# Mixing rows fetched by indirect transfers, sums of squares and low parts on VectorE, coefficients made tile by tile

## The chip, the cores and the metric

One core of a Trainium2 chip runs the whole layer as one program. The metric is the device time of one execution in microseconds (us); lower is better. Each time comes from a run on the chip; the profile is of one further execution of the same kernel.

## What is computed

The input is `x` of 4 batches, 512 tokens and 256 channels. Cut to what matters:

```python
xn = layernorm(x)
# gated linear recurrence
i, f, g = xn @ Wi.T, xn @ Wf.T, xn @ Wg.T
gate = sigmoid(f); v = silu(i) * (1 - gate)
o[t] = gate[t] * o[t-1] + v[t]                       # along the tokens of a batch
o = o * rsqrt(mean(o*o) + eps) * gnorm * g * sigmoid(g)
rec = o @ Wo.T
# routed experts that share one basis
probs = softmax(xn @ w_router)                       # 128 experts
topk_p, topk_idx = top_k(probs, 4)
topk_w = topk_p / (sum(topk_p) + eps)
basis = silu(xn @ w_gate) * (xn @ w_up)              # 8 rows of 128 per token
mix = p / (sum_k p + eps),  p = a0**2 + a1**2        # 128 experts x 8
mixed[t, e] = sum_k mix[topk_idx[t, e], k] * basis[t, k]
routed[t] = sum_e topk_w * expert_scale * (mixed @ w_down)
shared = (silu(xn @ sg) * (xn @ su)) @ sd
out = x + rec + routed + shared
```

Both kernels use that the four experts of a token only mix eight rows, so eight coefficients per token, `coef[t, k] = sum_e weight[t, e] * mix[idx[t, e], k]`, are all that is needed of them.

## The kernel before

The four batches run one after the other, each as four tiles of 128 tokens. Products of the projections are made in three parts (high times high, high times low, low times high), so each weight and each activation exists as a high and a low part. All weights stay in SBUF after a first load. The order of work on every engine is written out by hand, and semaphores hold the engines together; nothing is scheduled by a tool.

**TensorE** (lines 892 to 960) is the engine with most work. In a batch it runs the recurrence's three projections (`recurrence`, L719), the shared expert's two (`shared`, L719), then for every tile two `unit`s (L797: 24 products of 512 columns for one half of `gate` and `up`), and projections to the output (`project_channels`, `project_mixed`, L726). Between them lie small pieces: `transposes` of the next batch's normalised input (L734), `router` (L742), `chosen_transpose` (L806) and `coef_sums` (L812), `square_sums` (L820) and `mix_transpose` (L825). The banks of PSUM are few, so a projection into `wide[0]` or `wide[1]` waits until ScalarE or VectorE has read what lay there: `shared(b, 0, 0)` waits for `si_ready`, `shared(b, 0, 1)` for `shaact_ready`.

**ScalarE** applies the functions and makes high parts. In batches 1 to 3 its order is: the exponentials of the logits (L366) and the tanh of the forget gate (L371), a table load, `inputs`, `outgate`, `square` (L375, L379, L383) for each half d, `take_chosenT` (L387), and `gated_high`, `shared_act` (L391, L395) for each half.

**VectorE** finds the eight largest logits (`find`, L521), marks them (`mark`, L529), runs the recurrence (`recur`, `gate`: L537, L541, L547), and makes `chosen` (L553), the coefficients (`coefs`, L564 to L569), and per tile and half a product `basis` (L576) and four accumulating steps of `mix` (L589, L592). It also makes the moments of the next batch (`stats`, L488 to L495), `mean_square` (L597), `mixed_low` (L601), and the last sums (`residual`, `finish`: L610, L617). Batch 0 has its own order: there `stats(1)` stands ahead of the recurrence.

**GpSimd** issues the loads of the routed and the down weights (L300, L311) and the accumulating loads of their low parts (L303, L316). In each batch it makes `sumsq` (L319) and the low parts `gated_lo` and `sha_l` (L292), then `rpow` and `rscale` (L327, L329), and normalises the next batch (`normalise`: L285, L288). **SyncE** issues the loads of `x` and the other weights and stores the output.

The mixing coefficients before: `chosen` holds a token's exponentials where an expert is among its four and zero elsewhere; TensorE transposes it, ScalarE copies it (`chosenT`), TensorE multiplies it by `mixw`, the table of 128 experts by 8 with a column of ones, and VectorE divides.

Three waits of TensorE matter below: `unit(b, j, u)` waits until function and product of the tile before are read (`act_ready[u]`, `basis_ready[u]`), `project_mixed(b, j)` for `mixedTlo_ready`, and `transposes(b, h)` for the normalised tiles, `xn_ready`.

## Time and profile before

| | us |
|---|---|
| median of 3 runs | 212.83 (212.46 to 215.01) |
| the profiled execution, its own time | 212.73 |
| its span, first to last instruction | 210.9 |
| TensorE busy in the span | 204.7 |
| VectorE busy | 146.0 |
| ScalarE busy | 91.4 |
| GpSimd busy | 57.9 |

The profiled execution's time is 1.8 us longer than its span. Instruction times are counted from the span's start. Instructions of one engine overlap a little in the records, so a step is read from start to start.

### The profile page before, as it was taken

What the parts mean: (1) busy time and instruction counts of PE and PEld (TensorE: products, weight loads), DVE (VectorE), ACT (ScalarE), POOL (GpSimd) and SP (SyncE); (2) the same over time, 40 slices, a digit from 0 to 9 for tenths busy, and PEclk for the clock granted to TensorE, in tenths of its full rate; (3) what the DMA queues carried; (4) which work ended last, traced back from release to release, by engine and by line L of the source; (5) the groups of instructions that cost most, each with busy time, mean ns of one, the idle gap of its engine ahead of it and who ended that gap; (6) DMA issues with size and microseconds to landing.
All of it is one profiled execution on the core that took longest, in us unless ns stands there. A gap on an engine that the chain in (4) does not pass through costs nothing.

```text
span 210.9 us, 3141 instructions
## 1 busy us (share of the span) xinstructions
PE 204.7 (97%) x1127; PEld 174.7 (83%) x1127; DVE 146.0 (69%) x387; ACT 91.4 (43%) x177; POOL 57.9 (27%) x62
## 2 busy tenths in 40 slices
PE   7999989999999999999999999999999999999994
PEld 7899778788897878888898778888899778888883
DVE  2777779779585937678677756687688563666764
ACT  2579973233249453116129654213417773221120
POOL 1631276660000083490000065192000038020000
PEclk9999999999999999999999999999999999999999
DMA  4999991000000200000001020000001000000001
GB/s 127 375 410 240 169 165 36 3 25 2 25 28 25 78 23 3 0 0 25 28 9 41 0 99 5 0 2 25 27 1 50 2 0 3 0 2 25 3 25 50
DMA packets 7040, 11.36 MB, mean 54 GB/s; under 512 B 1008, under 2 KB 5232, under 8 KB 7024
## 3 DMA queue, kind: packets, MB, share of 16 engines
q0 software_dynamic: 1440, 5.51, 10.9%
q1 hardware_dynamic: 5008, 5.51, 7.6%
q10 hardware_dynamic: 576, 0.14, 0.4%
q8 instruction: 9, 0.15, 0.3%
q14 instruction: 7, 0.06, 0.1%
HBM read 9.05 MB, written 2.10 MB: 53 GB/s over the span
## 4 chain that ended last, share of the span: by engine, by line
PE 72%; ACT 11%; DVE 9%; issue 3%; DMA 3%; SPq 1%; DVEq 0%
PE gate_ps L797 20%; PE up_ps L797 19%; PE proj L726 9%; PE wide L719 9%; DMA rec_st<-rec_w 3%; PE wide L742 3%; ACT L375 2%; DVE mixed L592 2%; PE up_ps L726 2%; PE aux L812 2%; DVE si L537 2%; DVE state L541 2%; ACT si L375 1%; PE wide L734 1%; ACT th L371 1%
## 5 line engine op out<-in xcount | busy, mean ns | idle before, releaser
L405 ACT ACTIVATE act<-gate_ps 128x512 f32<-128x512 f32 x32 | 19.1, 598 | 76.7 <-PE gate_ps L797 76.7
L592 DVE SCALAR_TENSOR_TENSOR mixed<-basis,coef,mixed 128x128 f32<-128x128 f32 x112 | 41.4, 370 | 4.0
L576 DVE TENSOR_TENSOR basis<-act,up_ps 128x512 f32<-128x512 f32 x32 | 22.0, 688 | 26.7 <-ACT act L405 26.7
L319 POOL TENSOR_TENSOR state<-state 128x512 f32<-128x512 f32 x4 | 5.1, 1276 | 86.1 <-ACT state L383 86.1
L797 PE MATMUL gate_ps<-rou_hi,xT_hi 128*128 128x512 f32 x64 | 26.6, 416 | 0.0
L797 PE MATMUL gate_ps<-rou_hi,xT_lo 128*128 128x512 f32 x64 | 25.3, 396 | 0.0
L797 PE MATMUL up_ps<-rou_hi,xT_hi 128*128 128x512 f32 x64 | 25.3, 395 | 0.0
L797 PE MATMUL up_ps<-rou_hi,xT_lo 128*128 128x512 f32 x64 | 25.2, 394 | 0.0
L797 PE MATMUL up_ps<-rou_lo,xT_hi 128*128 128x512 f32 x64 | 25.2, 394 | 0.0
L797 PE MATMUL gate_ps<-rou_lo,xT_hi 128*128 128x512 f32 x64 | 25.1, 392 | 0.0
L719 PE MATMUL wide<-xT_hi,rec_hi 128*128 128x512 f32 (+1 forms) x40 | 15.7, 391 | 0.0
L288 POOL TENSOR_SCALAR xn<-x_sb,mv,rstd 128x256 f32<-128x256 f32 x12 | 15.2, 1280 | 0.6 <-POOL rstd L285 0.6
L719 PE MATMUL wide<-xT_hi,rec_lo 128*128 128x512 f32 (+1 forms) x40 | 15.4, 384 | 0.0
L719 PE MATMUL wide<-xT_lo,rec_hi 128*128 128x512 f32 (+1 forms) x40 | 15.3, 383 | 0.0
L797 PEld LDWEIGHTS gate_ps<-rou_hi,xT_lo 128*128 128x128 f32 x64 | 12.1, 189 | 2.8
L797 PEld LDWEIGHTS up_ps<-rou_hi,xT_lo 128*128 128x128 f32 x64 | 12.0, 188 | 2.8
L797 PEld LDWEIGHTS up_ps<-rou_hi,xT_hi 128*128 128x128 f32 x64 | 12.0, 188 | 2.8
L797 PEld LDWEIGHTS up_ps<-rou_lo,xT_hi 128*128 128x128 f32 x64 | 12.0, 188 | 2.8
L797 PEld LDWEIGHTS gate_ps<-rou_hi,xT_hi 128*128 128x128 f32 x64 | 12.1, 189 | 2.6
L797 PEld LDWEIGHTS gate_ps<-rou_lo,xT_hi 128*128 128x128 f32 x64 | 12.1, 189 | 1.7
L719 PE MATMUL wide<-xT_hi,sha_hi 128*128 128x512 f32 x30 | 12.5, 415 | 0.5 <-ACT sha_act L395 0.5
L719 PE MATMUL wide<-xT_hi,sha_lo 128*128 128x512 f32 x30 | 11.8, 394 | 0.0
(185 smaller groups left out, 464.2 us busy)
## 6 DMA issues: line engine op xcount, KB each, us to landing
rou_hi<-routed_w POOLq DMA_DIRECT2D x4, 512.0 KB, 6.4
rou_lo<-routed_w POOLq DMA_DIRECT2D x4, 512.0 KB, 7.0
out<-out_sb SPq DMA_DIRECT2D x16, 128.0 KB, 1.7
x_sb<-x SPq DMA_DIRECT2D x3, 512.0 KB, 3.6
rec_st<-rec_w SPq DMA_DIRECT2D x3, 256.0 KB, 5.6
down_hi<-down_w POOLq DMA_DIRECT2D x1, 640.0 KB, 8.1
down_lo<-down_w POOLq DMA_DIRECT2D x1, 640.0 KB, 6.2
x_sb<-x SPq DMA_DIRECT2D x2, 256.0 KB, 3.9
```

The lines of the kernel that those rows point to most:

```text
L288: nc.gpsimd.tensor_scalar(xn[:, j], x_sb[b % 2][:, j], mv[:, j, 0:1], rstd[:, j:j + 1], ALU.subtract, ALU.mult).then_inc(xn_ready, 1)
L319: nc.gpsimd.tensor_tensor(sumsq, state2[:, 0], state2[:, 1], ALU.add).then_inc(sumsq_ready, 1)
L375: nc.scalar.activation(si[:, d], input_ps[b][d][:], ACT.Silu).then_inc(si_ready, 1)
L405: nc.scalar.activation(act[u][:], gate_ps[u][:], ACT.Silu).then_inc(act_ready[u], 1)
L537: nc.vector.scalar_tensor_tensor(inflow[:, d], th[:, d], -1.0, si[:, d], ALU.add, ALU.mult).then_inc(inflow_ready, 1)
L541: nc.vector.tensor_tensor_scan(state[:, d], decay[:, d], inflow[:, d], 0.0, ALU.mult, ALU.add).then_inc(state_ready, 1)
L576: nc.vector.tensor_tensor(basis[u][:], act[u][:], up_ps[u][:], ALU.mult).then_inc(basis_ready[u], 1)
L592: nc.vector.scalar_tensor_tensor(m[:], basis[u][:, k * P:(k + 1) * P], c, m[:], ALU.mult, ALU.add).then_inc(mix_steps, 1)
L719: last = nc.tensor.matmul(ps, a, c, start=(n == 0), stop=(n == len(terms) - 1))
L726: last = nc.tensor.matmul(ps, a, c, start=(start and n == 0), stop=(stop and n == len(terms) - 1))
L742: last = nc.tensor.matmul(router_ps[b][:, j * NE:(j + 1) * NE], xT[:, k, j * P:(j + 1) * P], router_sb[:, k], start=(k == 0), stop=(k == K ...
L797: last = nc.tensor.matmul(ps[:], part[:, k, s], r[:, w, k], start=(k == 0 and n == 0 and r is rou_hi), stop=(k == KC - 1 and n == 1 and r ...
```

## The change

Transfers and table. The table `mixw` (128 experts by 8) is stored to HBM once, by SyncE. For each tile GpSimd issues four indirect transfers, one for each of a token's four experts, which bring for each of the 128 tokens the table's row of 8 numbers into `picked`. The experts' numbers come from `max_index` on VectorE in place of the marking. The four shares of a token come from four exponentials (`top_exps`, ScalarE) and small VectorE steps (`shares`). The eight coefficients are made tile by tile (`coefs(b, j)`: one product, one sum). `chosen`, its four transposes, its copy and the four products by `mixw` are gone in each batch.

Low parts. `sumsq`, `gated_lo` and `sha_l` move from GpSimd to VectorE in all batches.

Batch 0. VectorE makes two of the four negated copies `rou_lo` in place of ScalarE, and makes `stats(1)` after `mean_square(0)` and the low parts. The first load of `rec_w` goes ahead of the second half of `x`, `half_norm(0)` and `rec_low(0)` go ahead of the second half's statistics, `high(0, 0)` goes ahead of `rec_high(1)`, and GpSimd issues all four loads of the routed weights ahead of `half_rstd(1)`. `transposes` waits tile by tile.

```diff
+            sp.dma_start(rec_st[:, 0], rec_w[0]).then_inc(rec_loaded[0], 16)
             sp.dma_start(x_sb[0][:, HT:], x_v[0][:, HT:]).then_inc(x_loaded[0], 16)
-            for w in range(3):
+            for w in range(1, 3):
                 sp.dma_start(rec_st[:, w], rec_w[w]).then_inc(rec_loaded[w], 16)
             sp.dma_start(sha_st[:], shared_w).then_inc(sha_loaded, 16)
             sp.dma_start(x_sb[1][:], x_v[1]).then_inc(x_loaded[1], 16)
+            sp.wait_ge(mixw_steps, 6)
+            sp.dma_start(table, mixw[:]).then_inc(table_stored, 16)
...
+            def pick(b, j):
+                pool.wait_ge(rank_ready, b * NT + j + 1)
+                for e in range(TOPK):
+                    nc.gpsimd.indirect_dma_start(picked[:, j, e], None, table,
+                                                 bass.IndirectOffsetOnAxis(rank8[:, j, e:e + 1], 0)).then_inc(picked_loaded[j], 16)
...
             half_rstd(0)
-            rou_round(0)
-            rou_round(1)
+            for w in range(2 * NU):
+                rou_round(w)
             half_rstd(1)
-            rou_round(2)
-            rou_round(3)
             nc.gpsimd.dma_start(down_hi[:], down_w).then_inc(downhi_loaded, 16)
-            for w in range(2 * NU):
+            for w in range(2):
                 pool.wait_ge(rouneg_ready, w + 1)
                 rou_rest(w)
+            pool.wait_ge(table_stored, 16)
+            pick(0, 0)
+            for w in range(2, 2 * NU):
+                pool.wait_ge(rouneg2_ready, w - 1)
+                rou_rest(w)
+            pick(0, 1)
             pool.wait_ge(downneg_ready, 1)
             nc.gpsimd.dma_start(down_lo[:], down_w, accum_op=ALU.add).then_inc(downlo_loaded, 16)
+            pick(0, 2)
+            pick(0, 3)
             for b in range(NB):
-                pool.wait_ge(state2_ready, b * DC + DC)
-                nc.gpsimd.tensor_tensor(sumsq, state2[:, 0], state2[:, 1], ALU.add).then_inc(sumsq_ready, 1)
-                for d in range(DC):
-                    pool.wait_ge(gatedhi_ready, b * DC + d + 1)
-                    low_part(gated_lo[:, d], gated[:, d], gated_hi[:, d], gatedlo_ready)
-                for d in range(DC):
-                    pool.wait_ge(shah_ready, b * DC + d + 1)
-                    low_part(sha_l[:, d], sha[:, d], sha_h[:, d], shal_ready)
                 pool.wait_ge(meansq_ready, b + 1)
                 nc.gpsimd.tensor_tensor(rpow[:], meansq[:], neghalf[:], ALU.pow).then_inc(rpow_ready, 1)
                 wait_apart(pool, rpow_ready, b + 1)
                 nc.gpsimd.tensor_scalar(rscale[:], rpow[:], -0.5, 0.0, ALU.mult, ALU.add).then_inc(rscale_ready, 1)
                 if b < LAST:
                     normalise(b + 1)
+                    for j in range(NT):
+                        pick(b + 1, j)
...
+            def top_exps(b):
+                sc.wait_ge(shifted_ready, b + 1)
+                nc.scalar.activation(topexp[:], shifted[:], ACT.Exp).then_inc(topexp_ready, 1)
...
                     rec_high(0)
+                    high(0, 0)
                     rec_high(1)
-                    high(0, 0)
                     rec_high(2)
...
-                    rou_negate(2)
-                    rou_negate(3)
+                    top_exps(0)
                     for d in range(DC):
                         inputs(0, d)
                         outgate(0, d)
                     for d in range(DC):
                         shared_act(0, d)
+                    for d in range(DC):
+                        square(0, d)
+                    for d in range(DC):
+                        gated_high(0, d)
                     sc.wait_ge(downhi_loaded, 16)
                     nc.scalar.activation(down_lo[:], down_hi[:].bitcast(fp32), ACT.Copy, scale=-1.0).then_inc(downneg_ready, 1)
-                    take_chosenT(0)
-                    for d in range(DC):
-                        square(0, d)
-                    for d in range(DC):
-                        gated_high(0, d)
                 else:
                     for d in range(DC):
                         for j in range(d * HT, (d + 1) * HT):
                             exps(b, j)
                         forget(b, d)
-                    for d in range(DC):
-                        inputs(b, d)
-                        outgate(b, d)
-                        square(b, d)
-                    take_chosenT(b)
...
+            def rou_negate(w):
+                dve.wait_ge(rouhi_loaded[w], 16)
+                nc.vector.tensor_scalar(rou_lo[:, w], rou_hi[:, w].bitcast(fp32), -1.0, None, ALU.mult).then_inc(rouneg2_ready, 1)
...
+            def rank(b):
                 for j in range(NT):
-                    nc.vector.match_replace(marked[:, j], keys[:, j], logits[:, j], MARK).then_inc(marked_ready, 1)
+                    nc.vector.max_index(rank8[:, j], top8[:, j], logits[:, j]).then_inc(rank_ready, 1)
+                nc.vector.tensor_tensor(shifted[:], top8[:, :, 0:TOPK], top8[:, :, 0:1].to_broadcast([P, NT, TOPK]),
+                                        ALU.subtract).then_inc(shifted_ready, 1)
...
+            def shares(b):
+                dve.wait_ge(topexp_ready, b + 1)
+                nc.vector.reduce_sum(topsum[:], topexp[:], axis=AX.X).then_inc(topsum_ready, 1)
+                dve.wait_ge(topsum_ready, b + 1)
+                dve.wait_ge(exp_ready, b * NT + NT)
+                nc.vector.scalar_tensor_tensor(den[:], expsum[:], FFN_EPS, topsum[:], ALU.mult, ALU.add).then_inc(den_ready, 1)
                 dve.wait_ge(den_ready, b + 1)
                 nc.vector.reciprocal(deninv[:], den[:]).then_inc(deninv_ready, 1)
                 dve.wait_ge(deninv_ready, b + 1)
-                nc.vector.tensor_tensor(coef[:], sums[:, :, 0:NK],
-                                        deninv[:].rearrange("p (j o) -> p j o", o=1).to_broadcast([P, NT, NK]),
-                                        ALU.mult).then_inc(coef_ready, 1)
+                nc.vector.tensor_tensor(share[:], topexp[:], deninv[:].rearrange("p (j o) -> p j o", o=1).to_broadcast([P, NT, TOPK]),
+                                        ALU.mult).then_inc(share_ready, 1)
+
+            def coefs(b, j):
+                dve.wait_ge(picked_loaded[j], 16 * TOPK * (b + 1))
+                dve.wait_ge(share_ready, b + 1)
+                nc.vector.tensor_tensor(weighed[:, j], picked[:, j],
+                                        share[:, j].rearrange("p (e o) -> p e o", o=1).to_broadcast([P, TOPK, NK]),
+                                        ALU.mult).then_inc(weighed_ready, 1)
+                dve.wait_ge(weighed_ready, coefs_at(b, j + 1))
+                nc.vector.reduce_sum(coef[:, j], weighed[:, j].rearrange("p e k -> p k e"), axis=AX.X).then_inc(coef_ready, 1)
...
             tile_stats(0, slice(0, HT))
             moments(0, slice(0, HT))
+            half_norm(0)
+            rec_low(0)
             dve.wait_ge(x_loaded[0], 16)
             tile_stats(0, slice(HT, NT))
-            half_norm(0)
-            rec_low(0)
             moments(0, slice(HT, NT))
...
                 if b == 0:
-                    choose(0)
-                    stats(1)
+                    shares(0)
+                    for w in range(2, 2 * NU):
+                        rou_negate(w)
                     recur(0, 0)
                     recur(0, 1)
                     gate(0, 0)
                     gate(0, 1)
-                    coefs(0)
+                    coefs(0, 0)
                     shared_mul(0, 0)
                     shared_mul(0, 1)
-                    basis_mul(0, 0, 0)
+                    sum_squares(0)
                 else:
                     recur(b, 0)
-                    choose(b)
                     gate(b, 0)
                     recur(b, 1)
                     gate(b, 1)
                     shared_mul(b, 0)
-                    coefs(b)
+                    shares(b)
+                    gated_low(b, 0)
+                    gated_low(b, 1)
                     shared_mul(b, 1)
+                    sum_squares(b)
+                    coefs(b, 0)
                 if 0 < b < LAST:
                     stats(b + 1)
                 mix(b, 0, 0)
                 mix(b, 0, 1)
                 mean_square(b)
+                if b == 0:
+                    for d in range(DC):
+                        gated_low(0, d)
+                for d in range(DC):
+                    shared_low(b, d)
+                if b == 0:
+                    stats(1)
+                coefs(b, 1)
                 mix(b, 1, 0)
                 mixed_low(b, 0)
...
-                for k in range(KC):
-                    for t in range(HT):
+                for t in range(HT):
+                    pe.wait_ge(xn_ready, b * NT + h * HT + t + 1)
+                    for k in range(KC):
                         c = (k * HT + t) * P
...
                     recurrence(b, 2, 1, whole, outgate_ready)
-                    chosen_transpose(b)
                     pe.wait_ge(si_ready, b * DC + 2)
                     shared(b, 0, 0)
                     pe.wait_ge(gs_ready, b * DC + 2)
                     shared(b, 1, 0)
-                    coef_sums(b)
                     pe.wait_ge(shaact_ready, b * DC + 1)
```

## Rows read from the trace of the kernel before

**Rows 1.** The page: busy us of each engine, share of the span, instructions.
```profile
PE 204.7 (97%) x1127; PEld 174.7 (83%) x1127; DVE 146.0 (69%) x387; ACT 91.4 (43%) x177; POOL 57.9 (27%) x62
```

**Rows 2.** The chain in order of time, batch 1: start us, us, what.
```profile
66.02 1.28 ACT L375
...
73.84 0.49 ACT chosenT L387
...
95.25 0.87 PE wide L734 x8
```

**Rows 3.** Timeline, TensorE, batch 1: start us, us, engine, line, operation, tiles.
```profile
70.86 0.60 PE L806 MATMUL aux<-ident,chosen 128*128 128x128 f32 x4
71.22 0.48 PE L719 MATMUL wide<-xT_hi,sha_hi 128*128 128x512 f32 x1
...
73.85 0.39 PE L719 MATMUL wide<-xT_hi,sha_lo 128*128 128x512 f32 x1
...
75.38 0.50 PE L719 MATMUL wide<-xT_hi,sha_hi 128*128 128x512 f32 x1
```

**Rows 4.** Timeline, ScalarE, batch 1.
```profile
70.54 0.58 ACT L375 ACTIVATE si<-wide 128x512 f32<-128x512 f32 x1
...
74.74 0.59 ACT L395 ACTIVATE sha_act<-wide 128x512 f32<-128x512 f32 x1
```

**Rows 5.** Timeline, TensorE, head: the first products that read `xT_lo`.
```profile
9.75 0.51 PE L767 MATMUL wide<-xT_lo,rec_hi 128*128 128x256 f32 x2
```

**Rows 6.** Groups of instructions, by form: busy us, mean ns | idle before, releaser.
```profile
L303 POOL DMA_DIRECT2D rou_lo<-routed_w x4 | 3.5, 865 | 8.0 <-ACT rou_lo L353 7.9
...
L300 POOL DMA_DIRECT2D rou_hi<-routed_w x4 | 2.5, 622 | 0.0
...
L515 DVE TENSOR_TENSOR rec_lo<-rec_st,rec_hi 128x512 fp32r<-128x512 f32 x3 | 2.0, 687 | 0.3 <-ACT rec_hi L362 0.3
...
L329 POOL TENSOR_SCALAR rscale<-rpow 128x4 f32<-128x4 f32 x4 | 0.8, 195 | 0.8 <-POOL rpow L327 0.8
```

**Rows 7.** Timeline, VectorE, batch 0.
```profile
18.19 0.28 DVE L529 MATCH_REPLACE8 marked<-keys,logits 128x132 f32<-128x132 f32 x1
...
20.46 1.40 DVE L488 BATCH_NORM_STATS2 bn<-x_sb 128x6 f32<-128x256 f32 x4
...
22.75 0.17 DVE L495 TENSOR_SCALAR vareps<-mv 128x4 f32<-128x4 f32 x1
...
33.84 2.04 DVE L592 SCALAR_TENSOR_TENSOR mixed<-basis,coef,mixed 128x128 f32<-128x128 f32 x3
...
37.94 0.15 DVE L597 TENSOR_SCALAR meansq<-aux 128x4 f32<-128x4 f32 x1
...
39.41 1.13 DVE L592 SCALAR_TENSOR_TENSOR mixed<-basis,coef,mixed 128x128 f32<-128x128 f32 x3
```

**Rows 8.** Timeline, TensorE, batch 0.
```profile
31.45 0.40 PE L797 MATMUL gate_ps<-rou_hi,xT_hi 128*128 128x512 f32 x1
...
42.59 0.28 PE L726 MATMUL proj<-down_hi,mixedT_hi 128*128 128x256 f32 x1
...
45.84 1.04 PE L734 MATMUL wide<-ident,xn 128*128 128x128 f32 x8
```

**Rows 9.** Timeline, GpSimd, batches 0 and 1.
```profile
20.89 1.79 POOL L303 DMA_DIRECT2D rou_lo<-routed_w x2 [4.37 <-ACT rou_lo L353]
...
40.86 5.00 POOL L288 TENSOR_SCALAR xn<-x_sb,mv,rstd 128x256 f32<-128x256 f32 x4 [0.22 <-POOL rstd L285]
...
89.28 5.12 POOL L288 TENSOR_SCALAR xn<-x_sb,mv,rstd 128x256 f32<-128x256 f32 x4 [0.21 <-POOL rstd L285]
```

**Rows 10.** The accumulating loads of line 303: issue to landing.
```profile
DMA to landing us min/median/max: 5.8/7.0/7.9
```

**Rows 11.** Timeline, VectorE, batch 1.
```profile
63.40 0.28 DVE L529 MATCH_REPLACE8 marked<-keys,logits 128x132 f32<-128x132 f32 x1
...
86.44 0.15 DVE L597 TENSOR_SCALAR meansq<-aux 128x4 f32<-128x4 f32 x1
```

More of the change, by code:

```diff
@@ L80, in layer_kernel @@
         escaled = sb("escaled", [P, 1])
-        mixw = sb("mixw", [P, NK + 1])
+        mixw = sb("mixw", [P, NK])
+        table = nc.dram_tensor("mix_table", [NE, NK], fp32, kind="Internal").ap()
         ones = sb("ones", [P, 1])
@@ L101, in layer_kernel @@
         expsum = sb("expsum", [P, NT])
-        chosen = sb("chosen", [P, NT, NE])
-        chosenT = sb("chosenT", [P, T])
         den = sb("den", [P, NT])
@@ L652, in _ @@
             find(0)
-            mark(0)
+            rank(0)
             dve.wait_ge(small_loaded[2], 16)
@@ L688, in _ @@
                 finish(b, 0)
+                coefs(b, 2)
                 mix(b, 2, 0)
@@ L696, in _ @@
                 finish(b, 1)
+                coefs(b, 3)
                 mix(b, 3, 0)
@@ L709, in _ @@
                     finish(b, 3)
-                    mark(b + 1)
+                    rank(b + 1)
                 else:
```

113 lines of the change are left out of this document (51 added, 62 removed).

## The prediction, made before the changed kernel was run

> **What bounds the kernel now.** I read the page first: TensorE is busy 204.7 of 210.9 us, so at first sight all that counts is what TensorE no longer has to do [rows 1]. The chain of waits corrects this. In batches 1 to 3 it leaves TensorE after the forget gate and runs through ScalarE and VectorE for some nine microseconds, from the table load on; it comes back at `coef_sums`; the table load and the copy `chosenT` are on it [rows 2]. The timeline of the two engines shows why. The four transposes of `chosen` start at 70.86, and `shared(b, 0, 0)` at 71.22, just when ScalarE is done with the second `si` (70.54 + 0.58 = 71.12), for which it waits too. `coef_sums` occupies TensorE until 75.38, and `shared(b, 0, 1)` starts there, at the end of `sha_act` (74.74 + 0.59 = 75.33) [rows 3, 4]. The pieces taken away lie in waits that stay. Batches 2 and 3 repeat this at a distance of 49.3 us.
>
> **The sum is made against the profiled execution:** 212.7 us, span 210.9 and 1.8 around it; the median of the runs is 212.8, so what is said of the one holds for the other.
>
> **Head.** TensorE's third pair of products needs `xT_lo` and starts at 9.75, when `low(0, 0)` is done [rows 5]. The new order starts `half_norm(0)` at about 6.0 rather than 6.7, but puts `rec_low(0)` (0.69), the second half's statistics (0.75) and moments (0.5) ahead of `low(0, 0)`: 6.0 + 0.7 + 0.7 + 0.75 + 0.5 = 8.7. TensorE starts earlier and then waits for `xT_lo` as before. I take 0.3 us saved, between 0 (second half of `x` lands late, as its load is now third) and 0.5. It is no term of its own: it moves the start of the batch 0 chain below.
>
> **Price of one gather on GpSimd, g.** No indirect transfer is in this trace. Below, it can't cost less than issuing a plain load, 0.62; an accumulating one is 0.87 [rows 6]. Above, reading the row numbers could cost as much as a pass over 256 columns, 1.25 (a quarter of the 5.00 of `xn`) [rows 9], so 0.87 + 1.25 = 2.1. It handles 128 short rows one by one, so it is nearest to the accumulating form, plus a tiny GpSimd step of 0.20 [rows 6]: g = 1.05. Sixteen per batch are 16.8 us of GpSimd, which loses five passes per batch.
>
> **Batches 1 to 3.** Removed from the path: the copy `chosenT`, 0.49 on the chain [rows 2]. Added to it: `top_exps`, a ScalarE step of 16 elements that stands ahead of the table load at 66.02, on which all later steps hang [rows 2]; the short steps here cost 0.2, between 0.1 and 0.4. `sha_act` then ends at 75.33 + 0.2 - 0.49 = 75.05, and `shared(b, 0, 1)` starts 0.3 earlier; `shared(b, 0, 0)` starts 0.1 to 0.2 later. Removing 0.36 us of transposes gives nothing, since `si` is awaited. So 0.3 saved per batch (0.1 to 0.4), 0.9 in all.
>
> VectorE's new work: five passes of 0.69 [rows 6], `shares` (four small steps in place of three), four `coefs` of two small steps (0.45 with the wait between, at 0.2 a step as GpSimd's smallest shows [rows 6]), and `chosen` gone. I laid it out step by step. In batch 1 `shared_mul(b, 1)` ends at 78.8, `sum_squares` 79.4, `coefs(b, 0)` 79.9, `stats` 82.0, then `basis` and mixing to 84.2, the second half to 86.3 and `mean_square` at 86.3, where it is now (86.44) [rows 11]. The two `shared_low` and `coefs(b, 1)` then put `mixed_low(b, 0)` at 90.7; TensorE wants it at 91.6. So these are hidden by TensorE's units, with 0.9 us to spare; without that cover they would cost up to 1.4 + 0.45 per batch. GpSimd: the gathers begin when `rank` gives tile 0, as `mark` does at 63.40, and 16 × 1.05 end at 80.5; `rpow` follows `mean_square` at 86.6 as now, behind them in the queue. `xn` ends at 89.28 + 5.12 = 94.4 and the transposes start at 95.25 [rows 2, 9]. So there is nothing to pay while 63.7 + 16g stays under 86.6 + 0.6, or g under 1.45. The gathered rows are awaited at 79.5, long after. SyncE's table store stands ahead of the first output store, 25 us too early to matter.
>
> **Batch 0** is where the change costs. GpSimd's new queue: the number of tile 0 comes at 18.2 (18.19 + 0.28 - 0.3 of head) [rows 7]; `pick(0, 0)` takes 4g, to 22.4, and the accumulating loads 2 and 3 stand behind it and go out until 24.2, where they went from 20.89 to 22.68 [rows 9]. The copies they need are VectorE's by 22.0 (two of about 0.7). The landing takes 7.0 (5.8 to 7.9) [rows 10], so the last is there at 23.3 + 7.0 = 30.2 (29 to 31.2). Queued behind the gather's landing on VectorE are `coefs(0, 0)`, reached at 27.5, then `shared_mul`, `sum_squares` and the first `basis` (30.3); a landing as slow as a big load's (22.4 + 7.9 = 30.3) would bring that `basis` to 33.1, and TensorE wants it at 33.8. TensorE, without its table products, and with ScalarE freed of two copies of 1.0, could start `unit(0, 0, 1)` at 28.3; it starts at 30.2, still 1.2 ahead of 31.45, and ends at 33.0, the 1.2 ahead kept [rows 8].
>
> VectorE then: function 0.6, `basis` 0.7, four steps 1.45, so `mean_square` at 35.9, 2.0 ahead of 37.94 [rows 7]. Behind it now stand four low parts (2.6 start to start) and `stats(1)`, which took 20.46 to 22.92 = 2.45 [rows 7] in a place where nothing waited for it: moments at 40.9. Then `coefs(0, 1)` 0.45, `basis` and four steps 2.15, `mixed_low(0, 0)` 0.3: 43.9. TensorE arrives at `project_mixed(0, 0)` at 41.0, waits 2.9, and starts at 43.9 in place of 42.59 [rows 8]. Next is late: the transposes start at 45.84 + 1.3 = 47.1 [rows 8]. GpSimd: loads and gathers end at 18.2 + 4g + 1.75 + 4g + 0.85 + 8g = 20.8 + 16g = 37.6; `rpow` and `rscale` 1.4, to 39.0; it waits for the moments until 40.9, then `rstd` 1.2 and `xn` 5.1: 47.2, tile by tile in time for TensorE. By gathers alone `xn` is there at 28.5 + 16g, so they begin to set the end at g = 1.2. Batch 0 costs 1.3 us, the saved head in it; it could be 0 if the early landing of 29.0 and shorter steps fall together.
>
> A rule weighed against this. In batch 0 three mixing steps took 2.04 beside GpSimd's low parts and 1.13 when those were over [rows 7], so taking these from GpSimd frees VectorE, and I count mixing there at its undisturbed length. The Trainium skill, "SBUF — State Buffer", section "SBUF: two separate sides", says VectorE and GpSimd share a port pair that one holds for a whole instruction, and warns that GpSimd can't write its descriptors while VectorE runs a fast one-source pass; the first half agrees with that row. By its second half the gathers would be held behind VectorE's one-source passes (the page tells of a transfer of about 0.62 us alone and 3.1 beside such a pass). By that figure an estimate is g = 3.1 for each gather so hit, and if all were, the sum would be far over 217.
>
> **Rivals.**
> - Gathers dear on GpSimd (the slower side). GpSimd's queue ends too late for `rpow` and `xn`. It decides from g = 1.2 in batch 0 and 1.45 in batches 1 and 2, and passes 2% at 1.45. At g = 1.6: batch 0 28.5 + 25.6 = 54.1 against 47.6, 6.5 more on top of 1.3; batches 1 and 2, 63.7 + 25.6 = 89.3 against 87.2, 2.1 each: 212.7 + 7.8 + 4.2 - 0.9 = 223.8. For it: 64 transfers of an unseen kind, and 2.1 as upper end. Against: the plain forms cost 0.62 and 0.87.
> - The gathers held by VectorE's one-source passes, the page's rule made a mechanism: the decays and first mixing steps are the only such passes there beside them; if six passes each delay a gather by some 0.6 us (under the 0.69 of a two-source pass [rows 6], as for an estimate from above), that is 3.6 per batch. It is hidden in batches 1 and 2 (80.5 + 3.6 is under 87.2); in batch 0 `xn` comes at 28.5 + 16.8 + 3.6 = 48.9 against 47.6: 213.1 + 1.3 = 214.4.
> - TensorE's removed work comes out whole: per batch 0.36 and 1.3 (75.38 against 74.08, where the last product's slot ends), three times 5.0; batch 0 3.1 (its second table step and the wait); head 0.3: 204.3. For it: TensorE is busy 97%. Against: it waits for `si` and `sha_act` at just these places [rows 3, 4], and VectorE stands in the way in batch 0.
> - VectorE isn't late in batch 0: 212.7 - 0.9 - 0.3 = 211.5.
>
> **How the numbers follow.** Forecast 213.1 = 212.7 + 1.3 - 0.9, chance 0.50. Dear gathers 0.24, of which 0.21 pass 217. Held gathers 0.07 (214.4), VectorE in time 0.13 (211.5), the whole gain 0.06 (204.3). Two per cent, about what a measurement of this kernel can tell, is 4.3 us. Faster 0.06, same 0.73, slower 0.21. The range reaches from 211.0 (0.4 saved per batch, 0.5 at the head, batch 0 at 0) to 220.0 (g = 1.53); it leaves out the whole gain and the dearest gathers, about 0.18.
>
> **What would show it.** Right: `si` and `sha_act` end ScalarE's part ahead of TensorE's projections in batches 1 to 3, with TensorE idle 0.4 and 0.9 there; batches 48.9 to 49.1 us apart; a gather's start-to-start 0.9 to 1.2 on GpSimd; in batch 0 a wait of about 3 us ahead of `project_mixed(0, 0)` for `mixedT_lo`, and transposes at about 47.1. Wrong: GpSimd without a pause from the first gather to `rpow`; TensorE waiting for `xn`; batches under 48 us apart; `rou_lo` landed by 28.

## The result, and the profile after

The changed kernel takes 217.32 us (median of 4 runs, 217.09 to 217.88) against 212.91 for the kernel before in the same comparison (4 runs, 212.46 to 215.01): a ratio of 1.020, 95% interval 1.015 to 1.026. The forecast of 213.1 is 4.2 us low; the stated range of 211.0 to 220.0 holds the time. The profiled execution took 217.09, span 215.3.

The page of the changed kernel, engines first, as in [rows 1], then the slices of TensorE and of its clock, and one group of instructions:

```profile
PE 201.6 (94%) x1079; PEld 169.5 (79%) x1079; DVE 161.1 (75%) x438; ACT 88.4 (41%) x175; POOL 100.4 (47%) x106
...
PE   7899929969999989999999989999999989999993
...
PEclk9999996999999999999999999999999999999998
...
L309 POOL DMA_INDIRECT picked<-mix_table,rank x64 | 66.6, 1041 | 76.6 <-DVE rank L544 55.1
```

TensorE lost 3.1 us of work, and the kernel got longer. One slice, the sixth, has a 2 for TensorE, and the next a clock of 6 tenths: 27 to 38 us, batch 0. The transposes that begin the next batch say how much lies there (TensorE's part of the chain of waits: start, us, what):

```profile
50.50 0.87 PE wide L778 x8
...
99.53 0.87 PE wide L778 x8
```

They stood at 46.01 before, by the same view, and at 95.25 in batch 1 [rows 2]: 4.5 us lost in batch 0, and 49.03 instead of 49.24 from there to the next, 0.2 gained. Batch 2 repeats it (148.59, so 49.06 against 49.25). 4.5 - 0.4, and 0.3 lost after the last transposes, are the 4.4 between the spans. The 0.3 is a gain of 0.14 up to the last `act` (58.94 us behind the transposes against 59.08) and a loss of 0.45 behind it. That loss isn't the change's: from this `act` to the end it takes 7.8 us here, and 7.3 before and in experiment 1, where the same instructions stand there.

GpSimd in batch 0, timeline (start, us, engine, line, operation, tiles, in brackets the idle time before it and what ended it; compare [rows 9]):

```profile
19.43 1.08 POOL L309 DMA_INDIRECT picked<-mix_table,rank  x1 [3.20 <-DMA mix_table<-mixw]
20.82 1.07 POOL L309 DMA_INDIRECT picked<-mix_table,rank  x1 [0.30 <-issue]
22.20 0.94 POOL L309 DMA_INDIRECT picked<-mix_table,rank  x1 [0.30 <-issue]
23.44 0.94 POOL L309 DMA_INDIRECT picked<-mix_table,rank  x1 [0.30 <-issue]
24.39 1.93 POOL L316 DMA_DIRECT2D rou_lo<-routed_w  x2
...
41.97 0.94 POOL L309 DMA_INDIRECT picked<-mix_table,rank  x1 [0.30 <-issue]
42.94 1.06 POOL L338 TENSOR_TENSOR rpow<-meansq,neghalf 128x4 f32<-128x4 f32 x1
...
45.62 4.95 POOL L298 TENSOR_SCALAR xn<-x_sb,mv,rstd 128x256 f32<-128x256 f32 x4 [0.21 <-POOL rstd L295]
```

The chain of waits has the two transfers that count here (start, us, what; of the pair of loads at 24.39 it is the second):

```profile
13.60 5.56 DMA mix_table<-mixw
25.00 7.36 DMA rou_lo<-routed_w
```

The first gather waits for the table's store. A gather shows 0.94 to 1.1 us, but there are 0.30 more before the next. There is no pause from the first gather to `rpow`: 23.5 us, of which the three accumulating loads take some 2.9, so 1.29 us for each of 16 gathers.

TensorE in the same stretch, timeline, and below it a table of stretches whose last three columns are the granted clock, the DMA engines' share and their GB/s (compare [rows 8]):

```profile
32.49 0.47 PE L841 MATMUL gate_ps<-rou_hi,xT_hi 128*128 128x512 f32 x1 [4.08 <-DMA rou_lo<-routed_w]
...
35.32 0.63 PE L841 MATMUL up_ps<-rou_hi,xT_lo 128*128 128x512 f32 x1
```

The table (stretch, us, then busy us and instructions of TensorE, its weight loads, VectorE, ScalarE and GpSimd):

```profile
28.40:32.40 4.00, 0.01 (x1) 0.00 (x0) 2.68 (x6) 1.74 (x4) 3.38 (x4) 1.00 0.94 180
32.80:36.20 3.40, 3.40 (x10) 2.62 (x9) 0.00 (x0) 0.00 (x0) 2.76 (x3) 0.50 0.94 160
36.40:40.00 3.60, 3.60 (x21) 3.06 (x21) 2.52 (x7) 0.60 (x1) 2.69 (x4) 1.00 0.20 31
```

After four idle microseconds TensorE has a granted clock of 0.50, 1.2 instead of 2.4 GHz, for 3.4 us: ten products where a like stretch holds about fifteen (15 in the 3.4 us before the gap), and their records 0.43 us apart instead of 0.23. From 32.49 the twelve products last until 36.90, 4.4 us instead of 2.8.

VectorE, timeline (compare [rows 7]):

```profile
39.49 0.15 DVE L630 TENSOR_SCALAR meansq<-aux 128x4 f32<-128x4 f32 x1
39.56 1.28 DVE L573 TENSOR_TENSOR gated_lo<-decay,gated_hi 128x512 fp32r<-128x512 f32 x2
40.77 1.28 DVE L578 TENSOR_TENSOR sha_l<-sha_act,sha_h 128x512 fp32r<-128x512 f32 x2
41.97 1.40 DVE L501 BATCH_NORM_STATS2 bn<-x_sb 128x6 f32<-128x256 f32 x4
...
46.62 0.28 DVE L634 TENSOR_TENSOR mixedT_lo<-aux,mixedT_hi 128x128 fp32r<-128x128 f32 x1
```

`project_mixed(0, 0)` starts at 46.96 instead of 42.59 [rows 8]. In batch 0, then, two paths end together. One is the loads' landing, then the half clock, then VectorE's backlog, with `project_mixed`'s products at its end, and it brings TensorE to its transposes at 50.50. The other is GpSimd's queue, whose last `xn` is done at 50.57. The experiments take the links apart.

### The profile page after: what moved, and what is told of

It is laid out like the page before. It is cut to its first block, busy times and chain, and to the rows that moved or that the text cites. A ratio compares the mean times of both kernels' runs of the same rounds, so it can differ in the third digit from the quotient of the medians.

```text
span 215.3 us, 3163 instructions
## 1 busy us (share of the span) xinstructions
PE 201.6 (94%) x1079; PEld 169.5 (79%) x1079; DVE 161.1 (75%) x438; ACT 88.4 (41%) x175; POOL 100.4 (47%) x106
## 4 chain that ended last, share of the span: by engine, by line
PE 65%; DVE 14%; ACT 8%; DMA 7%; POOL 2%; issue 2%; DVEq 0%; POOLq 0%
PE gate_ps L841 20%; PE up_ps L841 19%; PE proj L770 9%; PE wide L763 8%; DVE state L558 3%; DMA rou_lo<-routed_w 3%; DMA mix_table<-mixw 3%; PE wide L786 2%; PE up_ps L770 2%; DVE si L554 2%; POOL picked L309 2%; ACT L392 2%; DVE mixed L625 2%; ACT state L400 2%; ACT si L392 2%
## 5 line engine op out<-in xcount | busy, mean ns | idle before, releaser
L309 POOL DMA_INDIRECT picked<-mix_table,rank x64 | 66.6, 1041 | 76.6 <-DVE rank L544 55.1
L625 DVE SCALAR_TENSOR_TENSOR mixed<-basis,coef,mixed 128x128 f32<-128x128 f32 x112 | 40.5, 361 | 4.0
L841 PE MATMUL gate_ps<-rou_hi,xT_lo 128*128 128x512 f32 x64 | 25.9, 404 | 0.0
L841 PE MATMUL up_ps<-rou_hi,xT_lo 128*128 128x512 f32 x64 | 25.8, 404 | 0.0
L841 PE MATMUL gate_ps<-rou_lo,xT_hi 128*128 128x512 f32 x64 | 25.6, 400 | 0.0
```

The lines of the kernel that those rows point to most:

```text
L309: nc.gpsimd.indirect_dma_start(picked[:, j, e], None, table, bass.IndirectOffsetOnAxis(rank8[:, j, e:e + 1], 0)).then_inc(picked_loaded[j] ...
L625: nc.vector.scalar_tensor_tensor(m[:], basis[u][:, k * P:(k + 1) * P], c, m[:], ALU.mult, ALU.add).then_inc(mix_steps, 1)
L841: last = nc.tensor.matmul(ps[:], part[:, k, s], r[:, w, k], start=(k == 0 and n == 0 and r is rou_hi), stop=(k == KC - 1 and n == 1 and r ...
```

## Experiments

All ratios are against the kernel before, measured beside each.

**1. Are the gathers of batch 0 the cause?** Twelve of the 64 are left out, all in batch 0, so its mixing weights are incomplete; all else is computed. The wait for the rows is counted down with them, and `picked` is set to zero once at the start.

```diff
-                for e in range(TOPK):
+                for e in range(1 if b == 0 else TOPK):
```

> The changed kernel with one gather per tile in batch 0 in place of four (12 of 64 gathers left out, so batch 0's coefficients hold one expert's share each; the rest is computed in full). Theory: batch 0's 4.4 us come from GpSimd's queue, so with 15 us less in it the loads 2 and 3 go out at about 21 rather than 24.4, land by 29, TensorE's unit(0,0,1) starts at about 29 with no 4 us idle and no stretch at the lower clock, VectorE's backlog then brings mixed_low(0,0) at 42 to 43 (42.6 before), xn(1) by 46.5: 212.2 to 213.2 us. Rival A, VectorE's backlog (low parts and stats(1) behind mean_square) is the cost: its length is not touched, so 216 to 217. Rival B, only the late table store: also 216.

Measured: 213.12, ratio 1.002 (0.999 to 1.006), span 210.5, granted clock 1.00. Its TensorE, timeline:

```profile
29.42 0.47 PE L843 MATMUL gate_ps<-rou_hi,xT_hi 128*128 128x512 f32 x1 [0.95 <-DMA rou_lo<-routed_w]
...
45.64 1.04 PE L780 MATMUL wide<-ident,xn 128*128 128x128 f32 x8
```

The whole loss is gone, and the clock doesn't fall after an idle 0.95 us. It is the time GpSimd spends on them: the low parts stay on VectorE here, and the second load lands after 7.27 us instead of 7.36, so it isn't the twelve transfers' traffic either.

VectorE's backlog is here too: TensorE waits 1.76 us for `mixedT_lo`. But it starts `project_mixed(0, 0)` at 42.26, ahead of the 42.59 before. With the loads in time the backlog costs nothing, since TensorE came to `unit(0, 0, 1)` at 29.42, 2.0 us earlier than before.

The ten executions say something of the clock. Seven have a mean granted clock of 0.998 to 1.00 and took 212.2 to 213.5 us, three have 0.992 and took 214.4 to 215.0. Half clock for 3.4 us, as seen above, would bring the mean to 0.992 (1.7 of 214 us, an estimate). So the clock very probably falls in these three, and costs about 1.9 us; none of them was profiled.

**2. The landing alone.** The accumulating loads 2 and 3 go ahead of the gathers.

```diff
-            pool.wait_ge(table_stored, 16)
-            pick(0, 0)
             for w in range(2, 2 * NU):
                 pool.wait_ge(rouneg2_ready, w - 1)
                 rou_rest(w)
+            pool.wait_ge(table_stored, 16)
+            pick(0, 0)
             pick(0, 1)
```

> The changed kernel with the accumulating loads 2 and 3 issued ahead of the table wait and the first four gathers, one edit in GpSimd's order. Theory: TensorE's idle 4.1 us ahead of unit(0,0,1) and the low clock vanish (start at about 28.5), but all sixteen gathers now start behind the loads, at about 23 rather than 19.4, so GpSimd ends them at 44.6 in place of 42.9 and xn(1) at 52.3 in place of 50.6: 218 to 219 us, slower than the changed kernel although its largest wait is gone. Rival, the late landing is the cost by itself: 213 to 214.

Measured: 221.39, ratio 1.038 (1.035 to 1.041), worse than expected by over 2 us. The unit starts at 29.86 with 1.14 us idle, at full clock; but the gathers now start at 23.46 and end at 45.34. VectorE waits 3.58 us for the first tile's rows, which makes `mixedT_lo` late. GpSimd's last row of batch 0, and what TensorE does:

```profile
48.14 4.98 POOL L298 TENSOR_SCALAR xn<-x_sb,mv,rstd 128x256 f32<-128x256 f32 x4 [0.22 <-POOL rstd L295]
```

```profile
44.31 0.39 PE L770 MATMUL proj<-down_hi,mixedT_hi 128*128 128x256 f32 x1 [2.44 <-DVE mixedT_lo L634]
...
45.33 0.63 PE L841 MATMUL up_ps<-rou_hi,xT_hi 128*128 128x512 f32 x1
...
50.63 0.44 PE L778 MATMUL wide<-ident,xn 128*128 128x128 f32 x2 [0.71 <-POOL xn L298]
51.83 0.63 PE L778 MATMUL wide<-ident,xn 128*128 128x128 f32 x2 [0.76 <-POOL xn L298]
```

The clock falls twice. Behind the 2.44 us without work the products stand 0.43 us apart from 45.3 to 48.3. TensorE then waits for `xn` tile by tile, and they stand 0.43 us apart again until 58.4 (mean granted clock 0.60 from 54 to 60). The expectation had the queue's lateness and not what follows it.

**3. The backlog alone.** `stats(1)` goes back to where VectorE has time.

```diff
                         rou_negate(w)
+                    stats(1)
                     recur(0, 0)
...
-                if b == 0:
-                    stats(1)
                 coefs(b, 1)
```

> The changed kernel with stats(1) back ahead of the recurrence, as before. Theory: GpSimd is free only at 42.9 and xn(1) is ready at 50.6 whatever VectorE does, so mixed_low(0,0) comes 2 us earlier and TensorE waits for xn(1) in its place: 216.6 to 217.6. Rival A, VectorE's backlog sets the end: 2 us saved, 215.2.

Measured: 217.75, ratio 1.022 (1.019 to 1.024). `mixedT_lo` came at 45.61 instead of 46.62, and nothing was gained, since TensorE waits for `xn` in its place:

```profile
51.84 0.44 PE L777 MATMUL wide<-ident,xn 128*128 128x128 f32 x2 [0.82 <-POOL xn L298]
```

In this profile TensorE was also idle longer ahead of `unit(0, 0, 1)`, 4.93 us instead of 4.08, so what the backlog is worth alone isn't seen here; that moving it doesn't help is.

**4. Landing and queue together.** As in 2, and `pick(0, 3)` stands behind `normalise(1)`, so that four gathers are no longer ahead of `rpow`.

```diff
             pick(0, 2)
-            pick(0, 3)
...
                     normalise(b + 1)
+                    if b == 0:
+                        pick(0, 3)
```

> As the kernel with the loads first, and the four gathers of batch 0's last tile moved behind the normalising of batch 1. Theory (the three chains end together, so all must be shortened): gathers of three tiles end at 39.5, before the moments of batch 1; xn(1) by 46.5; no idle ahead of unit(0,0,1): 212.2 to 213.2 us. Rival A: 216 or more, since VectorE's order is that of the changed kernel. Rival, a wait for the last tile's rows takes its place: TensorE or VectorE waits at coefs(0,3), 214 to 216.

Measured: 214.51, ratio 1.009 (1.006 to 1.011), clock 1.00 in the profiled execution and four more, 0.992 in the two longest (215.6 and 215.7). Two thirds of the loss are gone, but it is 1.3 above the expected. VectorE, timeline:

```profile
30.27 0.19 DVE L602 TENSOR_TENSOR weighed<-picked,share 128x32 f32<-128x32 f32 x1 [3.46 <-DMA picked<-mix_table,rank]
...
43.78 0.28 DVE L635 TENSOR_TENSOR mixedT_lo<-aux,mixedT_hi 128x128 fp32r<-128x128 f32 x1
```

The first tile's rows, now fetched behind the loads, hold `coefs(0, 0)` for 3.46 us, and its successors with it. In the three orders tried (the changed kernel's, 2 and 4) whatever stands first on GpSimd in batch 0 makes another consumer late.

**5. Half the gathers.** As in 1, with two per tile; eight of the 64 are left out in batch 0.

> The changed kernel with two gathers per tile instead of four in batch 0, 8 of the 64 left out (the mixing weights of batch 0 are therefore incomplete; everything else is computed). Theory of the queue with its second effect: GpSimd is free of its picks 8 x 1.25 = 10 us earlier, well before mean_square, but the accumulating loads behind pick(0,0) still come 1.25 us later than with one gather, so the unit (0,0,1) waits one to two us and VectorE's backlog stands: 213.2 to 214.5. Theory of the end of the queue alone: nothing is left to gain below the point where GpSimd is no longer last, so the same as with one gather per tile, 212.8 to 213.3. Theory of a cost per gather wherever it stands: half way between 213.1 and 217.3, so 214.8 to 215.6.

Measured: 215.76 in five executions (213.99 to 215.82), ratio 1.014 (1.013 to 1.016); the profiled one took 217.56. No theory's band holds it well; the third, 214.8 to 215.6, is nearest, and for a reason it doesn't name. GpSimd and TensorE, timelines:

```profile
22.41 1.93 POOL L316 DMA_DIRECT2D rou_lo<-routed_w  x2
...
40.17 1.42 POOL L339 TENSOR_TENSOR rpow<-meansq,neghalf 128x4 f32<-128x4 f32 x1 [4.84 <-DVE meansq L631]
```

```profile
32.43 0.77 PE L843 MATMUL gate_ps<-rou_hi,xT_hi 128*128 128x512 f32 x1 [4.04 <-DMA rou_lo<-routed_w]
```

The queue was free 4.8 us before it was needed, so it isn't what costs 2.6 us against experiment 1. The loads left 1.2 us later than there (22.41 against 21.22). In this execution the landing was longer too (9.28 us against 7.27), TensorE started 3.0 us later, and the half clock was back, for some 6.4 us. That is more than the other five show, and why the landing took so long stays open. Those five have mean granted clocks of 0.989 to 0.992, and 0.997 in the shortest, 213.99, where seven of experiment 1's ten have 0.998 to 1.00. So in four of them part of the clock is lost too, with GpSimd's queue very probably out of the way as in the profile. The late landing with its clock is then enough to lose some of the 4.4 us. By experiment 2 the late queue is enough too, with the loads in time: it reaches TensorE by `picked` and by `xn`.

**6. Can the table come earlier?** Its store goes out from ScalarE's queue.

```diff
-            sp.wait_ge(mixw_steps, 6)
-            sp.dma_start(table, mixw[:]).then_inc(table_stored, 16)
...
                     rou_negate(0)
+                    sc.wait_ge(mixw_steps, 6)
+                    nc.scalar.dma_start(table, mixw[:]).then_inc(table_stored, 16)
                     rou_negate(1)
```

> The changed kernel with the store of the table issued from ScalarE's queue instead of SyncE's, at about the same time (14 us). Theory that the 5.6 us to its landing come from the transfers ahead of it in SyncE's queue: it lands within 3 us, the first gather starts with the ranks at 17.9 instead of 19.4, all three chains of batch 0 come up to 1.5 us earlier: 215.6 to 216.6. Theory that they come from DMA engines kept busy by the routed weights whatever the queue: it lands at 19 us again, 217.0 to 217.6.

Measured: 218.01, ratio 1.026 (1.023 to 1.029), above both bands. Issue to landing was 4.8 us instead of 5.6, so most of it isn't SyncE's queue. In the changed kernel the DMA engines are busy without a pause from 12 to 20 us, mostly with the routed weights; that these make the small store slow fits, and wasn't tried. GpSimd and VectorE, timelines:

```profile
18.93 1.55 POOL L307 DMA_INDIRECT picked<-mix_table,rank  x1 [2.52 <-DVE rank L544]
20.79 1.10 POOL L307 DMA_INDIRECT picked<-mix_table,rank  x1 [0.31 <-issue]
```

```profile
18.79 0.75 DVE L550 TENSOR_SCALAR decay<-th 128x512 f32<-128x512 f32 x2
```

The view names `rank`, but the first gather waits only for tile 0's numbers, there at 18.0. What it waited for was the table, issued at 13.8 and landed 4.8 us later. It started 0.5 us earlier than in the changed kernel, took 1.55 us instead of 1.08, and the second started at 20.79 as before (20.82). So the loads went out at 24.39 as in the changed kernel, and an earlier table was in effect not tested.

**7. The head alone** on the kernel before: the order of the first loads, of the rounding and the first statistics, and transposes that wait tile by tile.

> The kernel before with the changed kernel's head alone (order of the first loads, of ScalarE's rounding and of the transposes); router, mixing and low parts as before. Theory: in the changed kernel the first 128x512 product begins 0.4 us earlier and nothing else of the head counts, so 212.3 to 213.0, a ratio of 0.996 to 1.000. Rival (the new head is itself part of the loss in batch 0, by later loads of the routed weights): above 213.5.

Measured: 212.31 (11 runs) against 212.65 (15 runs), ratio 0.998 (0.997 to 0.999): 0.3 us, the head's share.

**8. Batch 0 as before, the change from batch 1 on**: the new head, coefficients by TensorE and low parts on GpSimd in batch 0; gathers, VectorE's low parts and `coefs` tile by tile in batches 1 to 3.

```diff
-                pool.wait_ge(state2_ready, b * DC + DC)
...
+                if b == 0:
+                    pool.wait_ge(state2_ready, b * DC + DC)
...
                 if b < LAST:
                     normalise(b + 1)
+                    if b == 0:
+                        pool.wait_ge(table_stored, 16)
+                    for j in range(NT):
+                        pick(b + 1, j)
```

> Batch 0 as in the kernel before (marking, transposes, table products, low parts on GpSimd, stats(1) early), with the new head; gathers and low parts on VectorE from batch 1 on. Theory: all of the loss is batch 0, so this gives back the 4.5 and keeps 0.2 per batch and 0.4 of the head: 211.4 to 212.2 us. Rival, gathers and VectorE's low parts cost in every batch: 214 or more.

Measured: 211.22, ratio 0.991 (0.988 to 0.993), a little under the expected. The batches are 48.8 us apart, 0.4 under those before. That the change loses in batch 0 and gains a little in the others is thus seen from both sides.

**9. Why so little in the others?** ScalarE stands between TensorE's projections. ScalarE in batch 1 of the changed kernel, timeline:

```profile
70.46 0.21 ACT L384 ACTIVATE topexp<-shifted 128x16 f32<-128x16 f32 x1
...
74.66 0.64 ACT L400 ACTIVATE state<-state 128x512 f32<-128x512 f32 x1 [1.29 <-DVE state L558]
75.20 0.58 ACT L392 ACTIVATE si<-wide 128x512 f32<-128x512 f32 x1
...
78.92 0.58 ACT L408 ACTIVATE sha_act<-wide 128x512 f32<-128x512 f32 x1
```

The second `si` stands behind `square(1, 0)`, which waits for VectorE's scan, though its own input is ready. In four kernels ScalarE does first what TensorE awaits: the changed one (shown), the one before (there `take_chosenT` stays, behind `square(b, 0)`), that of 8 and that of 4:

```diff
+                        if d == 1:
+                            top_exps(b)
                         forget(b, d)
-                    top_exps(b)
                     inputs(b, 0)
                     outgate(b, 0)
-                    square(b, 0)
                     inputs(b, 1)
                     outgate(b, 1)
-                    square(b, 1)
-                    for d in range(DC):
-                        gated_high(b, d)
-                        shared_act(b, d)
+                    square(b, 0)
+                    shared_act(b, 0)
+                    square(b, 1)
+                    gated_high(b, 0)
+                    gated_high(b, 1)
+                    shared_act(b, 1)
```

> The changed kernel with ScalarE's order in batches 1 to 3 altered alone: top_exps ahead of the second tanh, both inputs and outgate ahead of square(b, 0), shared_act(b, 0) ahead of square(b, 1). Theory: the removed TensorE work (1.8 us per batch) was worth only 0.2 because shared(b,0,0) and shared(b,0,1) wait for si and sha_act; in the new order si(1) ends at about 74.7 rather than 75.8 of batch 1 and sha_act(0) at 77.5 rather than 79.5, shared(b,0,1) starts 1.2 to 1.4 earlier, three times: 213.3 to 214.0 us. Rival: VectorE or GpSimd's queue of gathers bounds the batches now, and the order gives under 0.3 per batch: 216.5 to 217.3.

> The same order of ScalarE put into the kernel before (chosenT ahead of shared_act(b, 0)), all else as before. Theory: there the transposes and the table products fill TensorE's waits, so the order gives only the tail of coef_sums, 0.3 to 0.4 per batch: 211.5 to 212.2 us. Rival, the order is worth the same with or without the TensorE work, 1.3 per batch: 209.

> The hybrid with ScalarE's altered order in batches 1 to 3. Theory: 1.2 to 1.4 per batch more than the hybrid: 207.6 to 208.5 us, faster than both kernels. Rival, GpSimd's sixteen gathers at 1.25 each or VectorE, idle nowhere from 83 to 97 in batch 1, becomes the bound as TensorE gets ahead: 209.5 to 211.5.

> The changed kernel with the accumulating loads ahead of pick(0,0), pick(0,3) behind normalise(1), and ScalarE's order of batches 1 to 3 rearranged as in f1_after_order. If the two gains add: 214.5 less the 3 us that the order gave on the changed kernel, 211.2 to 212.0. If the order gives its whole 1.4 us in each of three batches: 210.2 to 211.0. In neither case as good as the hybrid with the same order (207.2), since batch 0 still pays for its gathers.

| kernel, with ScalarE's new order | us | ratio (95%) | us from batch 1's transposes to batch 2's |
|---|---|---|---|
| changed | 214.60 | 1.008 (1.004 to 1.012) | 47.6 |
| before | 211.47 | 0.993 (0.991 to 0.995) | 48.7 |
| as in 4 | 211.71 | 0.996 (0.994 to 0.997) | 47.6 |
| as in 8 | 207.16 | 0.972 (0.970 to 0.975) | 47.4 |

By the rows of the table, the second and the fourth came out a little under the times expected, the third within, and the changed kernel 0.6 us above. The profiled execution of that one took 212.94 at a mean granted clock of 0.991; the four longest, 213.82 to 215.61, have 0.984. In the third all four executions have 0.987 to 0.992. Its profile shows where the clock fell: behind a wait in batch 0 that the kernel of 4 has too, and behind which it stayed at 1.00 there. TensorE in these two, timelines, the one with the new order first:

```profile
43.98 0.58 PE L773 MATMUL proj<-down_hi,mixedT_hi 128*128 128x256 f32 x1 [2.14 <-DVE mixedT_lo L637]
```

```profile
44.12 0.39 PE L771 MATMUL proj<-down_hi,mixedT_hi 128*128 128x256 f32 x1 [2.32 <-DVE mixedT_lo L635]
```

The chain of waits in the kernel of 8 with the new order, batch 1, and GpSimd's rows ahead of its `xn`:

```profile
45.49 0.87 PE wide L823 x8
...
62.04 14.05 PE wide L808 x60
...
92.92 0.87 PE wide L823 x8
```

```profile
83.54 0.94 POOL L321 DMA_INDIRECT picked<-mix_table,rank  x1 [0.30 <-issue]
84.51 1.32 POOL L351 TENSOR_TENSOR rpow<-meansq,neghalf 128x4 f32<-128x4 f32 x1
```

All sixty products of the projections run in one piece of 14.05 us, with ScalarE no longer between them. The change (gathers, with the low parts on VectorE) is worth 1.1 us per batch in the new order (48.7 against 47.6) and 0.2 in the old; the order alone is worth 0.5. Neither does much without the other: against the kernel before, measured beside them, the order gives 1.65 us, the change from batch 1 on 1.9, and both together 5.96. The kernel of 8 with the new order, 2.8% faster than the one before, is the best of the study. Its GpSimd no longer waits for `meansq`: the last gather ends at 84.48 and `rpow` starts at 84.51. Its `xn` ends at 92.29 for transposes at 92.92, so the gathers' price is now nearly the bound of batches 1 and 2 as well. The changed kernel gains 2.7 us in its median (214.60 against 217.32), with runs from 212.94 to 215.61.

## Where the prediction was right and where it missed

The time lies in the stated range and the small gains of batches 1 to 3 came as said, but the forecast's own chain did not bring it there. 213.1 had batch 0 at +1.3, by VectorE's backlog, and it was +4.5, by GpSimd's queue and what follows from it. The range reached to 220.0 for dear gathers only, and their path is the one that it had right: 28.5 + 16g gives `xn` at 49.1 with the measured g of 1.29, and at 50.3 with the first gather 1.2 us later; seen 50.57. By the prediction's own sum (against 47.6) that is 214.6 and 215.8 us; the gains of batches 1 to 3 and the last microseconds, 0.4 and 0.45 us worse than taken, bring it nearer. The other path, with the half clock in no term, came out at the same 50.5. It is luck that it did, and that the range holds the time in spite of it.

**Head: right.** Said 0.3, between 0 and 0.5. The first products that read `xT_lo` start at 9.36 instead of 9.75 [rows 5], and 0.3 us is what experiment 7 gives.

**Price of a gather: missed.** "g = 1.05" and "start-to-start 0.9 to 1.2". The operation takes 0.94 to 1.1, as taken, but 0.30 lie between it and the next gather, and the sum needed start to start: 1.25 in a run, 1.29 over batch 0. The working said the queue sets the end from g = 1.2 and then took a price below. With 1.29 its "20.8 + 16g" gives 41.4, and 42.6 with the later start of the first gather; seen 42.9. The signal given for "wrong", no pause from the first gather to `rpow`, is what the trace shows. This is the rival of dear gathers in its mild form: it passes its threshold of 1.2 in batch 0, and stays below the g = 1.45 that batches 1 and 2 need (1.34 in batch 1, where `rpow` still waits 1.0 us for `meansq`).

**The table's store: missed.** "25 us too early to matter" was said of the output stores behind it. What depends on it is `pick(0, 0)`, which the forecast let start at 18.2, with tile 0's ranks; it starts at 19.43. A small transfer among large ones was taken at nothing, against 5.56 us.

**Landing of `rou_lo`: missed by 2.2 us, and with it the clock.** Forecast 30.2 (29 to 31.2), found 32.4. The terms: start of the gathers 1.2, four of them 0.8 more (4.96 against 4.2), landing 7.4 against 7.0. Behind it a step failed for which there was no term: the forecast took "the 1.2 ahead kept", as if an idle TensorE cost only the idle time. The granted clock of 0.50 added 1.6 us. So `mean_square` came at 39.49 and not 35.9.

**VectorE's backlog in batch 0: there, but not what costs.** From `mean_square` to `mixed_low(0, 0)` it forecast 8.0 us (35.9 to 43.9), and it took 7.4. The wait ahead of `project_mixed(0, 0)` was there, 1.9 us instead of 2.9, since TensorE was itself late. But the forecast made this wait its whole cost of batch 0, 1.3 us. Experiment 3 takes two microseconds of it away and gains nothing. Experiment 1 keeps it, and has `project_mixed(0, 0)` 0.3 us earlier than before, and 212.2 to 213.5 us where the clock stays up. The term that failed is "mean_square at 35.9": with the loads in time it came at 34.88, and the 7.3 us behind it fit into the lead that TensorE had.

**Batch 0 in sum:** +1.3 forecast, +4.5 found. It was a sum for one chain. A late start, dear gathers and a slow clock pushed both paths, and curing one link leaves the others (experiments 2, 3 and 5).

**Batches 1 to 3: right.** Said 0.3 each (0.1 to 0.4); 0.2, 0.2 and 0.1 found, 0.5 in all against 0.9, by the waits named: `top_exps` costs the 0.21 us ahead of the table load, and TensorE waits for `si` and `sha_act` as before (longest weight-load waits 0.6 and 1.1 us). What VectorE took over is hidden in these batches: `mean_square` and low parts are in time for TensorE. The rival that TensorE's removed work comes out whole failed at exactly those waits, and experiment 9 shows that they come from ScalarE's order: with another, 1.4 us more per batch come out (49.0 against 47.6). The kernel before gains 0.5 by that order, so the removed work is worth 1.1 there, two thirds of the 1.66 that the rival counted.

**The rule weighed.** That VectorE holds the gathers was a rival with a chance of 0.07. Here is GpSimd beside VectorE in batch 1 of the changed kernel, timelines:

```profile
72.36 0.95 POOL L309 DMA_INDIRECT picked<-mix_table,rank  x1 [0.31 <-issue]
73.62 1.76 POOL L309 DMA_INDIRECT picked<-mix_table,rank  x1 [0.30 <-issue]
75.68 0.94 POOL L309 DMA_INDIRECT picked<-mix_table,rank  x1 [0.30 <-issue]
76.93 1.64 POOL L309 DMA_INDIRECT picked<-mix_table,rank  x1 [0.30 <-issue]
```

```profile
73.40 1.22 DVE L558 TENSOR_TENSOR_SCAN state<-decay,si 128x512 f32<-128x512 f32 x1
...
76.60 1.22 DVE L558 TENSOR_TENSOR_SCAN state<-decay,si 128x512 f32<-128x512 f32 x1
```

Two of sixteen gathers are longer, by 0.8 and 0.7 us. Both start while a scan runs, which has two sources, and end 0.76 and 0.75 us behind its end. The gather at 72.36 started ahead of a pass with two sources (`si`, 72.61) and took 0.95. Beside one-source passes none came near 3 us; the longest that started within one is the first of experiment 6, with 1.55. The Trainium skill, "SBUF — State Buffer", section "SBUF: two separate sides", says the shared port pair is held for the whole instruction by a VectorE operation with two SBUF inputs too, against a GpSimd operation that reads SBUF. For gathers that start within the scan the trace agrees; that the scan is the cause is read from the overlap alone and wasn't tried. In batches 1 and 2 it is hidden.

## What to carry to other kernels

Price a queue of DMA issues on GpSimd start to start, not by the length of one: sixteen gathers are 20 us of that engine here. The Trainium skill, "Perfetto Trace Analysis", section "GPSIMD Engine Instruction", says to time that engine by the spacing of consecutive instructions, and the 0.94 against 1.25 us here agree. Where a forecast comes out near a threshold, give the chains beside it their own sums; and where TensorE would be idle for two microseconds or more, count a stretch at half clock as possible behind it, 1.6 us here, in some executions and not in others. A change that frees TensorE in mid-stage pays only when the engine ahead of it issues what TensorE waits for first; here neither the order on ScalarE nor the gathers gave 2 us alone, and both together gave 6.

## What the runs showed of the hardware

- TensorE's granted clock fell to 0.50 with idle times of 4.0 to 4.9 us, in each of five profiles that had one in batch 0 (the changed kernel and those of 3, 5, 6 and the first of 9). It stayed there for 3.4 us in the changed kernel, with TensorE at work; in 3, 5 and 6 it fell while TensorE was still idle, and the stretch was some 6.5 us. It stayed at 1.00 after 0.95 to 1.14 us (those of 1, 2 and 4) and after 1.6 to 1.9 (the changed one and those of 1, 5 and 6).
- In between it went either way at the same place, ahead of `project_mixed(0, 0)`: 0.50 for about 3.4 us after 2.44 us idle (2) and 2.14 (the third of 9), 1.00 after 2.32 (4). In 2 it fell a second time, where TensorE waited for `xn` three times by 0.7 us. So the executions of one kernel differ: three of ten in 1 and two of seven in 4 have a lower mean clock, 0.992, and are one to two microseconds longer.
- A gather of 128 rows costs GpSimd 0.94 us and 0.30 to the next; the first ones of batch 0 took 1.38 start to start.
- A store of 4 KB took 5.6 us to land from SyncE's queue and 4.8 from ScalarE's, while the DMA engines were busy with weights.
- The last accumulating load of 512 KB landed after 7.27 us, issued at 22.0 (1), after 7.36, issued at 25.0 (the changed kernel), and after 9.28, issued at 23.0 (5); the cause stays open.
- A gather that started while a scan ran on VectorE took 1.76 and 1.64 us instead of 0.94.
